# A 16-expert mixture computed by expert: rows scattered, 144 routed tiles, results added by indirect transfers

### What is the reference?

```python
scores = jax.nn.sigmoid(x @ gate_w.T)                      # 16 experts
topk_w, topk_idx = jax.lax.top_k(scores, 4)
topk_w = topk_w / (topk_w.sum(-1, keepdims=True) + 1e-20)
combine = zeros((T, E)).at[arange(T)[:, None], topk_idx].add(topk_w)
g = silu(einsum('th,ehi->tei', x, expert_gate))            # h = 256, i = 128
u = einsum('th,ehi->tei', x, expert_up)
expert_out = einsum('tei,eih->teh', g * u, expert_down)
y = einsum('te,teh->th', combine, expert_out)
shared_out = silu(x @ shared_gate) * (x @ shared_up) @ shared_down
return y + shared_out
# stages
x = x + 0.5 * L0_ffn(layernorm(x))     # 16 experts
x = x + L0_attn(layernorm(x))
x = x + 0.5 * L0_ffn(layernorm(x))     # 16 experts, the same weights
x = x + 0.5 * L1_ffn(layernorm(x))
x = x + L1_attn(layernorm(x))
x = x + 0.5 * L1_ffn(layernorm(x))
```

### What was edited?

`ffn0` is written anew in two passes. The first goes through the 32 tiles with the shared expert and the router only; for every group of four tiles VectorE finds the four experts of each row and the row's place in each expert's region, and GpSimd scatters the normalised rows (256 values, 16 combine weights, the row's number) to these regions of a DRAM tensor, 128 indirect transfers in all. A table of 144 tiles (expert, first row) is then computed, and each engine reads its entry into a register. The second pass loads each of the 144 tiles of 128 rows, computes one expert on it, and adds the result to one of two DRAM tensors by an indirect transfer with addition. At the end both tensors are loaded and added to x. The two tensors are cleared, and the regions' ends padded, by transfers in the first pass. Outside of `ffn0`, x is loaded in 8 parts of four tiles, with a semaphore for each, and the first stage waits part by part.

```diff
-        for r in units (4 quads, shared) of every tile: gate, up, transpose, down
+        @block.sync
+            def body(i, first, last):
+                for u in range(RING):                                    # 8
+                    if not first:
+                        sp.wait_ge(added[u % 2], 16 * (4 * i - 3 + u // 2))
+                    at = sp.value_load(row_of[0:1, bass.ds(i * RING + u, 1)], min_val=0, max_val=E * REGION)
+                    sp.dma_start(xg[:, u, :], rows_dram[bass.ds(at, P), :]).then_inc(fetched[u], 16)
+            peeled(sp, NT // RING, body)                                 # NT = 144
...
+            for c in range(4):
+                for n, acc in enumerate(accs):
+                    sp.dma_start(back[n][:, at, :], acc.rearrange("(t p) d -> p t d", p=P)[:, at, :]).then_inc(returned[c], 16)
+        @block.gpsimd
+            for n in range(groups):                                      # 8
...
+                pool.wait_ge(routed, n + 1)
+                for t in range(GT):                                      # 4
+                    for k in range(TOP):                                 # 4
+                        nc.gpsimd.indirect_dma_start(rows_dram, bass.IndirectOffsetOnAxis(index[:, n, t, k:k + 1], 0),
+                                                     rowbuf[:, at + t, :], None).then_inc(scattered[n % 2], 16)
+            for n in range(NT):
+                pool.wait_ge(ey_done, n + 1)
+                if n >= ACCS:                                            # 2
+                    pool.wait_ge(added[n % ACCS], 16 * (n // ACCS))
...
+                token = xg[:, n % RING, ID:ID + 1].bitcast(I32)
+                nc.gpsimd.indirect_dma_start(accs[n % ACCS], bass.IndirectOffsetOnAxis(token, 0), y[:, n % YR, :], None,
+                                             compute_op=ALU.add).then_inc(added[n % ACCS], 16)
+        @block.scalar     (second pass, each tile)
+                    nc.scalar.activation(silu[:, b, 0:I], gu_ps[b][:, 0:I], ACT.Silu).then_inc(esilu_done, 1)
+                        nc.scalar.copy(hT_hi[:, 1 - b, 0:I], ehT_ps[1 - b][:, 0:I]).then_inc(ehhi_done, 1)
+                        ex_high(n + 2, b)
+                        nc.scalar.copy(y[:, v % YR, :], y_ps[b][:, 0:D]).then_inc(ey_done, 1)
+        @block.vector
+            def normalise(t):
+                if t >= 2 * GT and t % GT == 0:
+                    dve.wait_ge(scattered[t // GT % 2], 16 * TOP * GT * (t // GT // 2))
+                nc.vector.tensor_scalar(rowbuf[:, t % (2 * GT), 0:D], x[:, t, :], mv[:, t, 0:1], rstd[:, t:t + 1],
+                                        ALU.subtract, ALU.mult).then_inc(xn_done, 1)
+            def route(n):                                # every four tiles: some 35 small chained operations
+                mask_vector(dve, scores)
...
+                nc.vector.tensor_scalar(index[:, n], best[:, :, 0:TOP], -1.0, None, ALU.add).then_inc(routed, 1)
...
+                    e = dve.value_load(expert_of[0:1, bass.ds(n, 1)], min_val=0, max_val=E - 1)
+                    nc.vector.scalar_tensor_tensor(hidden[:, b, 0:I], gu_ps[b][:, I:2 * I], xg[:, u, bass.ds(e + D, 1)],
+                                                   silu[:, b, 0:I], ALU.mult, ALU.mult).then_inc(eh_done, 1)
+        @block.tensor     (second pass, each tile)
+                    e = pe.value_load(col_of[0:1, bass.ds(n, 1)], min_val=0, max_val=(E - 1) * W)
+                    pe.wait_ge(exlo_done, n + 1)
+                    split_product(gu_ps[b][:, 0:W], xT_hi, xT_lo, gu_hi, gu_lo, chunks).then_inc(egu_done, 1)
+                        etranspose_h(n - 1, 1 - b)
+                        etranspose_x(n + 2, (u + 2) % RING, b, 16 * (i + 1 + (u + 2) // RING))
+                        e2 = pe.value_load(col_of[0:1, bass.ds(n - 2, 1)], min_val=0, max_val=(E - 1) * W)
+                        edown(n - 2, b, e2)
 def build_program(nc, args, out, consts):
-                for h in halves:
-                    sp.dma_start(x[:, h, :], x_dram[:, h, :]).then_inc(loaded, 16)
-                sp.wait_ge(loaded, 16 * (1 + len(halves)))
+                for n, landed in enumerate(arrived):
+                    at = slice(n * g.x_group, (n + 1) * g.x_group)
+                    sp.dma_start(x[:, at, :], x_dram[:, at, :]).then_inc(landed, 16)
```

More of the change, by code:

```diff
@@ L203, in chained, with ffn0 @@
     return chain
-def ffn0(g, x, tiles, name):
+def ffn0(g, x, tiles, name, arrived=None):
     nc = g.nc
-    E, I, QUAD = 16, 128, 4
-    units = [QUAD * I] * (E // QUAD) + [D]
-    NU = len(units)
+    E, I, TOP, GT, UNIT = 16, 128, 4, 4, 4
+    groups = tiles // GT
+    REGION, ROW, ID = tiles * P + P, 288, D + E
+    NT = tiles * TOP + E
+    HALVES = (NT + P - 1) // P
+    RING, YR, ACCS = 8, 4, 2
+    W = 2 * I
+    NW = KC * UNIT * W
     a = g.args
+    I32 = mybir.dt.int32
+    rows_dram, accs = g.rows_dram, g.accs
     with ExitStack() as ctx:
@@ L248, in ffn0 @@
-        scored, chain_sem, routed = sem("scored"), sem("chain"), sem("routed")
+        gu_hi, gu_lo = (st.sb(f"gu_{p}", [P, KC, E * W], F32R) for p in ("hi", "lo"))
+        dn_hi, dn_lo = (st.sb(f"dn_{p}", [P, E * D], F32R) for p in ("hi", "lo"))
+        sgu_hi, sgu_lo = (st.sb(f"sgu_{p}", [P, KC, 2 * D], F32R) for p in ("hi", "lo"))
+        sdn_hi, sdn_lo = (st.sb(f"sdn_{p}", [P, KC, D], F32R) for p in ("hi", "lo"))
+        staged = st.sb("staged", [P, 2, NW + UNIT * D])
+        router = st.sb("router", [P, KC, E])
@@ new lines, in ffn0 @@
+        rt_hi, rt_lo = (st.sb(f"rt_{p}", [P, KC, E], F32R) for p in ("hi", "lo"))
+        earlier, ones = st.sb("earlier", [P, P]), st.sb("ones", [P, P])
+        base, tile_no, pad = st.sb("base", [P, E]), st.sb("tile_no", [P, HALVES]), st.sb("pad", [P, ROW])
+        blank = st.sb("blank", [P, D])
+        rowbuf = st.sb("rowbuf", [P, 2 * GT, ROW])
+        score = st.sb("score", [P, 2, GT, E])
+        before = st.sb("before", [P, GT + 1, E])
+        combine, total = st.sb("combine", [P, GT, E]), st.sb("total", [P, GT])
@@ new lines, in ffn0 @@
+        past = st.sb("past", [P, HALVES, E])
+        skipped = st.sb("skipped", [P, HALVES, E])
+        expert, first, real = (st.sb(n, [P, HALVES]) for n in ("expert", "first", "real"))
+        plan = st.sb("plan", [P, HALVES, 3])
+        expert_of = st.sb("expert_of", [1, NT], I32)
+        col_of = st.sb("col_of", [1, NT], I32)
+        row_of = st.sb("row_of", [1, NT], I32)
+        xg = staged[:, 0, 0:RING * ROW].rearrange("p (r c) -> p r c", c=ROW)
+        y = staged[:, 1, 0:YR * D].rearrange("p (r c) -> p r c", c=D)
@@ new lines, in ffn0 @@
+        bank = [st.ps(f"bank{b}", [P, 512]) for b in range(8)]
+        xT_ps, gu_ps = bank[0:2], bank[2:4]
+        hT_ps, out_ps, logit_ps, rank_ps = bank[4:8]
+        ehT_ps, y_ps = (bank[4], bank[6]), (bank[5], bank[7])
+        router_loaded, consts_loaded, shared_loaded = sem("router_loaded"), sem("consts_loaded"), sem("shared_loaded")
+        w_loaded = [sem(f"w_loaded{u}") for u in range(E // UNIT)]
+        w_hi, w_lo, ready = sem("w_hi"), sem("w_lo"), sem("ready")
+        scored, chain_sem, counted, ranked, routed = (sem(n) for n in ("scored", "chain", "counted", "ranked", "routed"))
@@ L260, in parts @@
[L260 to L279, removed]
+        fetched = [sem(f"fetched{b}") for b in range(RING)]
+        added = [sem(f"added{b}") for b in range(ACCS)]
+        exT_done, exhi_done, exlo_done = sem("exT_done"), sem("exhi_done"), sem("exlo_done")
@@ new lines, in ffn0 @@
+        egu_done, esilu_done, eh_done = sem("egu_done"), sem("esilu_done"), sem("eh_done")
+        ehT_done, ehhi_done, ehlo_done = sem("ehT_done"), sem("ehhi_done"), sem("ehlo_done")
+        edown_done, ey_done = sem("edown_done"), sem("ey_done")
+        returned = [sem(f"returned{b}") for b in range(4)]
+        mv, rstd, rstd_done, ln_vector, ln_gpsimd = layernorm_stats(g, st, x, tiles, sem, arrived)
+        chain = chained(chain_sem)
+        chosen, mask_vector = top_k_mask(g, st, GT, E, TOP, chain)
@@ new lines, in ffn0, with unit_parts, unit_of @@
+        N_CONSTS = 5
+        s_gu = staged[:, 0, 0:KC * 2 * D].rearrange("p (k n) -> p k n", k=KC)
+        s_dn = staged[:, 0, KC * 2 * D:KC * 3 * D].rearrange("p (k n) -> p k n", k=KC)
+        def unit_parts(u):
+            s = staged[:, 1 - u % 2, :]
+            return (s[:, 0:NW].rearrange("p (k n) -> p k n", k=KC), s[:, NW:])
+        def unit_of(gu, dn, u):
+            return gu[:, :, u * UNIT * W:(u + 1) * UNIT * W], dn[:, u * UNIT * D:(u + 1) * UNIT * D]
+        SPLIT_AT = {3 + 6 * u: u for u in range(E // UNIT)}
@@ L280, in ffn0 @@
+        back = [(gu_hi[:].bitcast(F32), gu_lo[:].bitcast(F32))[n].rearrange("p k (t d) -> p (k t) d", d=D)
+                for n in range(ACCS)]
         block = ctx.enter_context(nc.Block())
@@ L284, in _ @@
             sp.dma_start(router[:], a["L0_ffn_gate_w"].rearrange("(k p) e -> p k e", p=P)).then_inc(router_loaded, 16)
```

(208 more changed lines are left out.)

317 lines of the change are left out of this document (153 added, 164 removed).

### What does the profiler show before the change?

How to read it: one execution, slowest core, us unless ns; L and a number is a source line. 1 busy time by engine, 2 the same in 40 slices (tenths; PEclk the granted TensorE clock), 3 DMA queues, 4 the chain that set the end, 5 groups by cost and what they waited for, 6 DMA issues and landing times. The chain is left out here.

```text
span 4258.8 us, 110407 instructions
## 1 busy us (share of the span) xinstructions
PE 3341.0 (78%) x44172; PEld 2839.4 (67%) x44172; DVE 2353.1 (55%) x5860; ACT 1026.0 (24%) x1889; POOL 655.2 (15%) x861
## 2 busy tenths in 40 slices
PE   4999999556665666666459999996995878788698
PEld 3899999455555555555349999995775666666576
DVE  6444444375665666666364444444774566565476
ACT  1222222222222222222012222222002333333100
POOL 3000000221111111111030000001002444444100
PEclk9999999765676666766559999996995788778699
DMA  3000000000000000000020000000000000000001
GB/s 107 1 0 0 0 0 0 16 3 4 4 3 4 4 3 4 4 4 3 2 67 1 0 0 0 0 0 20 0 0 21 1 0 0 0 0 0 20 0 40
DMA packets 42869, 35.76 MB, mean 8 GB/s; under 512 B 5354, under 2 KB 42106, under 8 KB 42530
## 3 DMA queue, kind: packets, MB, share of 16 engines
q1 hardware_dynamic: 42530, 30.74, 2.4%
HBM read 26.54 MB, written 4.19 MB: 7 GB/s over the span
## 5 line engine op out<-in xcount | busy, mean ns | idle before, releaser
L388 DVE TENSOR_TENSOR s_ffn_hT_lo<-s_ffn_hT_ps,s_ffn_hT_hi 128x512 fp32r<-128x512 f32 (+1 forms) x320 | 204.3, 638 | 685.2 <-ACT s_ffn_hT_hi L338 685.2
L414 DVE SCALAR_TENSOR_TENSOR s_ffn_hidden<-s_ffn_up_ps,s_ffn_combine,s_ffn_silu 128x128 f32<-128x128 f32 x1024 | 288.5, 345 | 97.9 <-PE s_ffn_up_ps L450 94.9
L450 PE MATMUL s_ffn_out_ps<-s_ffn_down_hi,s_ffn_hT_hi 128*128 128x256 f32 x1152 | 325.4, 282 | 3.2 <-DVE s_ffn_hT_lo L388 3.2
L348 ACT ACTIVATE s_ffn_silu<-s_ffn_gate_ps 128x512 f32<-128x512 f32 (+1 forms) x320 | 177.5, 555 | 623.3 <-PE s_ffn_gate_ps L450 623.3
L450 PE MATMUL s_ffn_out_ps<-s_ffn_down_hi,s_ffn_hT_lo 128*128 128x256 f32 x1152 | 326.6, 284 | 0.0
L450 PE MATMUL s_ffn_out_ps<-s_ffn_down_lo,s_ffn_hT_hi 128*128 128x256 f32 x1152 | 326.3, 283 | 0.0
L665 DVE SCALAR_TENSOR_TENSOR x<-s_ffn_y_ps,s_ffn_combine,x 128x256 f32 (+1 forms) x512 | 247.8, 484 | 110.5 <-PE s_ffn_y_ps L706 76.0
L450 PE MATMUL s_ffn_up_ps<-s_ffn_up_hi,s_ffn_xT_hi 128*128 128x512 f32 (+1 forms) x640 | 264.0, 413 | 0.0
L338 ACT CAST s_ffn_hT_hi<-s_ffn_hT_ps 128x512 fp32r<-128x512 f32 (+1 forms) x320 | 173.9, 544 | 363.5 <-PE s_ffn_hT_ps L463 363.5
L450 PE MATMUL s_ffn_gate_ps<-s_ffn_gate_hi,s_ffn_xT_hi 128*128 128x512 f32 (+1 forms) x640 | 242.8, 379 | 2.0 <-DVE s_ffn_xT_lo L382 2.0
L450 PE MATMUL s_ffn_up_ps<-s_ffn_up_hi,s_ffn_xT_lo 128*128 128x512 f32 (+1 forms) x640 | 238.5, 373 | 0.0
(11 more groups left out here) (353 smaller groups left out, 7932.5 us busy)
## 6 DMA issues: line engine op xcount, KB each, us to landing
x<-in_L_attn_x_dram SPq DMA_DIRECT2D x4, 1024.0 KB, 9.7
s_ffn_staged<-n_L_ffn_expert_gate_dram SPq DMA_DIRECT2D x16, 256.0 KB, 4.1
s_ffn_staged<-in_L_ffn_expert_up_dram SPq DMA_DIRECT2D x16, 256.0 KB, 4.7
s_ffn_staged<-n_L_ffn_expert_down_dram SPq DMA_DIRECT2D x8, 512.0 KB, 6.2
s_ffn_staged<-in_L_ffn_expert_w_dram SPq DMA_DIRECT2D x16, 256.0 KB, 4.5
out_dram<-x SPq DMA_DIRECT2D x4, 1024.0 KB, 8.6
s_ssd_w_in<-in_L_attn_W_in_dram SPq DMA_DIRECT2D x2, 640.0 KB, 4.6
s_ffn_staged<-n_L_ffn_shared_gate_dram SPq DMA_DIRECT2D x4, 128.0 KB, 2.1
```

Of the source, the lines that this page charges most:

```text
L348: nc.scalar.activation(silu[:, u % 2, 0:w], gate_ps[u % 2][:, 0:w], ACT.Silu).then_inc(silu_done, 1)
L388: nc.vector.tensor_tensor(hT_lo[:, b, 0:w], hT_ps[:, 0:w], hT_hi[:, b, 0:w].bitcast(F32), ALU.subtract).then_inc(hlo_done, 1)
L414: h = nc.vector.scalar_tensor_tensor(hidden[:, u % 2, cols], up_ps[u % 2][:, cols], combine[:, bass.ds(t, 1), e], silu[:, u % 2, cols], AL ...
L450: mm = nc.tensor.matmul(out, l[s], r[m], start=(start and k == 0 and j == 0), stop=(stop and k == n - 1 and j == 2))
```

### What were the times without the change?

| | |
|---|---|
| median of 3 runs | 4269.66 us (4266.76 to 4275.69) |
| the profiled execution | 4260.59 us, span 4258.8 us |
| its mean granted TensorE clock | 0.812 |
| PE busy | 3341.0 us (78%) |
| PE weight loads busy | 2839.4 us (67%) |
| DVE busy | 2353.1 us (55%) |
| ACT busy | 1026.0 us (24%) |
| POOL busy | 655.2 us (15%) |
| DMA | 35.76 MB, mean 8 GB/s |

### Did it help?

Run time went up by 1.4%.

The changed kernel takes 4326.64 us (4320.53 to 4336.42, 4 runs) beside 4268.21 us before (medians of 4 runs each): a ratio of 1.0137, 95% interval 1.0113 to 1.0161. It is slower by 58 us, where 3910 us had been predicted.

What follows compares the result with a forecast made beforehand. TensorE, the bound before, was to give way to transfers and waits: 20 + 160 + 30 + 360 + 40 = 610 us a mixture stage against 788, saving 178 us twice, 4270 - 356 = 3914 us; predicted 3910 us, 8 in 10 between 3690 and 4190.

Steps and rivals of the forecast that it cites:

- a sum of five terms a mixture stage: Each mixture stage: start 20, first pass 160, plan and padding 30, second pass 360, bringing back 40; 610 us against 788.
- That TensorE would stop being the bound: Both mixture stages: TensorE's matmuls fall to at most 394 us a stage instead of 665, so it no longer binds.
- The first pass at 5 us a tile, 160 us, by the scatters alone: First pass: GpSimd issues 128 scatters at 1.2 us each, four a tile; VectorE's routing stays just under that.
- The second pass at 2.5 us a tile, 360 us: Second pass, 144 tiles: each add takes 4 to 5 us with its issue, two under way, and waits for the add two before.
- Start, plan and return: 20 + 30 + 40 us: Each mixture stage: layer-norm start 20 us, plan and padding 30 us, bringing back 8 MB at the 1 MB loads' rate about 40 us.
- Nothing outside the mixture was forecast to change: Rest of the kernel: no term in the sum; only the early start on x's parts was to give a few us more.
- The way to the other side: Mixture stages: adds land only after 8 us, 4 us a routed tile, lower clock; stage 846 us, time 4386 us; slower 0.12.

### Why was the prediction wrong?

The forecast was 3910 us by a sum of five terms a mixture stage (the first and the third of the program's six), 610 us; the stages took 788 and 782 us, and attention, the stage between them, which was left out of the sum, took 42.5 us more. Besides, the sum took 788 us for both stages before, which is where the first one ends; the second held 772.0 us, so the forecast was 16 us too low by that alone. Point by point:

- **That TensorE would stop being the bound** was right: its busy time fell by 536 us, and in neither pass does it work without gaps.
- **The first pass at 5 us a tile, 160 us, by the scatters alone: this is the step that failed.** The price of a scatter was right, though no row had been given for it (estimated 1.2 us, measured 1.26 us from one to the next); that VectorE's routing would run beside the scatters and stay just under them was not. From the first scatter to the end of the last it took 289 us. Two sets of row buffers and VectorE's order make routing (about 21 us a group of four tiles) and scattering (20 us) take turns. With a third set of buffers alone, a change that removes no work, the scatters span 177 us, each mixture stage takes 676 us instead of 788 and 782, and the kernel takes 4117.34 us: 3.6% faster than before instead of 1.4% slower. That the two engines take turns is the main cause of the outcome.
- **The second pass at 2.5 us a tile, 360 us** was 10% low: 2.77 us, 400 us. The reason given first, each add waiting for the add two before it, was wrong, so that the size came out near was luck. The adds land in 3.8 us, two under way, and GpSimd waits for one only twice; what sets the pace is TensorE's queue, with gaps of 0.44 and 0.78 us behind the two register reads, named in the prediction only as a possibility. With one read ahead of the loop (so that one expert's weights serve all tiles) a tile took 2.34 us and the kernel 4189.58 us, and then the adds did bind.
- **Start, plan and return: 20 + 30 + 40 us** came to 53 (until the first scatter) + 13 + 33 us. The sum of these three is 9 us low. The 40 us to bring back 8 MB did not follow from the row named for it: 9.7 us for 1 MB makes 78 us for eight one after another. The start was the one underestimated, because five tiles must pass through the shared expert and the router before the first scatter can be issued.
- **Nothing outside the mixture was forecast to change.** Attention lost 42.5 us, most of the 58 us by which the kernel is slower. The new mixture's code has another length, so the pauses of 1.5 to 2.4 us that recur every 256 of TensorE's instructions fall 116 instructions later in attention's loop (modulo 256), inside runs of matmuls instead of beside waits for VectorE. In a period of this loop, 3,840 instructions, the trace has 15 packets of 16.4 KB on the instruction queue, one for each 256. With 116 idle instructions ahead of all work, the changed kernel's attention took 1342.4 us and the kernel 4289.66 us, 0.55% slower than before, so this loss alone did not decide the sign; with 140 of them the old kernel, otherwise untouched, took 4303.92 us with 1384.8 us of attention. The Trainium skill, Advanced Engine Details and Errata, section ISA Cache, gives TensorE a cache of 128 KB in lines of 16 KB, 256 instructions. The trace agrees on the spacing of 256 and on 16 KB for each. By the page's figures such a cache would hold 2,048 instructions, an estimate, and a period of this loop has more.
- **The way to the other side** that was named, adds landing after 8 us under a lower clock, did not happen: they land in 3.8 us, and the granted clock of the second pass was 0.99. It was the first pass that ran at a low one, 0.65 (0.79 with the third set of buffers). (The 270 us that were added there to 576 us for everything but the routed tiles are 20 us more than the 250 us of the main sum, with nothing that says why.) The time ended on that side by a route that was not named.

With both causes taken away, by the third set of buffers and 116 idle instructions together, the kernel took 4073.08 us, 4.5% faster than before: inside the predicted range (3690 to 4190), but 163 us above the point. Nearly all of this is two stages of 680 us instead of 610, 9 us ahead of the first one, and the 16 us by which 788 us was too much for the second.

### What carries over to other kernels?

When two engines pass groups through buffers, write down in each engine's own program order which wait comes right after which piece of work; two sets give no overlap if one engine refills a set before it does the work that the other is waiting for. A sum of the slowest engine per pass holds only where that order lets the others run beside it. And in a kernel with a long loop (here 3,840 TensorE instructions a period, brought in anew each time), compare the untouched stages too: new code ahead of such a loop can cost or give back as much as the change itself, and some idle instructions ahead of it are a cheap test.

### What did the runs show of the hardware?

- An indirect scatter of 128 rows occupies GpSimd's queue for 0.96 us, 1.26 us from one to the next, and lands 2.5 us after issue; with addition it is 1.56 us and 3.8 us.
- A register read in TensorE's queue takes 0.30 us itself, but, in this kernel's second pass, leaves a gap of 0.44 to 0.78 us before the next weight load. The Trainium skill, DMA: Bandwidth & Descriptors, section Latency and other measured facts, puts the floor of such a load near 600 ns; the gaps are of that size, the instruction itself is shorter.
- The pauses of TensorE in attention's loop stand at 94 or at 210, modulo 256, counted in instructions from the loop's first projection. Attention, unchanged, took 1342 to 1347 us with them at 94 (three kernels) and 1385 to 1403 us at 210 (four kernels). In the three pairs that differ by idle instructions alone the difference is 41, 44 and 56 us, 3 to 4% of the stage.
